# Weight preparation and key-value sums of a two-layer block, joined in one software pipeline

## What was changed

`prepare_weights` and the old `phase_kv` become one phase, written out without a loop as 44 steps. In a step each engine does one part of several tiles: tile t is measured by VectorE in step t, normalised in t+4, transposed by TensorE in t+5, copied by ScalarE in t+6, projected in t+7, biased in t+8, put through exp in t+9, finished in t+10 and summed in t+11. The rounding is cut into twelve pieces of at most 512 columns, now all on VectorE, each in two halves (scales, values) in two successive steps from step 6 to 29. The transposes of weights are 23 units, one a step from step 14 on, each copied out of PSUM by one instruction, which also multiplies by gamma where VectorE did so. The first rows, the key and value columns of the projection and their bias are loaded ahead of the other weights. VectorE adds the bias to the keys alone; that of the values is added to the sums at the end of a batch. The sums of a batch of 16 tiles stay in PSUM. GpSimd only raises the variance to the power of minus one half.

```diff
-def prepare_weights(nc, ctx, w, T):
+KV_LAST_LAG = 12
+ROUND_STEPS = (6, 8, 10, 12, 14, 16, 18, 20, 22, 24, 26, 28)
+TURN_FIRST = 14
+
+
+def phase_kv(nc, w, T, NT):
...
+        rounds = []
+        for which in ("gate", "up"):
+            for m, k, rows in ((0, 2, P), (2, 2, P), (4, 1, P), (full, 1, tail)):
+                rounds.append((which, nat[which][0:rows, m:m + k, :].rearrange("p m c -> p (m c)"), rows, k * C))
+        halves = ((0, HF // 2), (HF // 2, HF))
         for ch in range(CC):
+            for lo, hi in halves:
+                rounds.append(("down", nat["down"][:, ch, lo:hi], P, hi - lo))
+        assert len(rounds) == len(ROUND_STEPS)
+        GATE_DONE, UP_DONE, DOWN_DONE = 4, 8, 12
...
+        order = list(range(0, 4)) + list(range(12, 15)) + list(range(15, 19)) + list(range(4, 8)) + list(range(19, 23)) + list(range(8, 12))
...
+        unit_at = {step: [] for step in range(NT + KV_LAST_LAG)}
+        for n in range(len(order)):
+            unit_at[TURN_FIRST + n].append(n)
...
+            load_x(0)
+            by_rows(T["wqkv"][:, :, C:3 * C], w["Wqkv"][:, C:3 * C], C, wkv_loaded)
+            load_row(*T["rows"][0], bias_loaded)
+            load_x(1)
+            by_rows(nat["gate"], w["fp4_gate"], HF, gate_loaded)
+            by_rows(nat["up"], w["fp4_up"], HF, up_loaded)
+            load_x(2)
+            by_rows(nat["down"], w["fp4_down"], C, down_loaded)
+            load_x(3)
+            sp.dma_start(nat["w1l"][:, :], w["w1_l"]).then_inc(turn_loaded, 16)
+            by_rows(nat["w2l"], w["w2_l"], C, turn_loaded)
+            by_rows(nat["w1h"], w["w1_h"], 1024, turn_loaded)
+            load_x(4)
+            by_rows(nat["w2h"], w["w2_h"], C, turn_loaded)
+            load_x(5)
+            by_rows(T["wqkv"][:, :, 0:C], w["Wqkv"][:, 0:C], C, loaded)
+            by_rows(T["wg"], w["Wg"], C, loaded)
+            load_x(6)
+            by_rows(T["wu"], w["Wu"], C, loaded)
+            by_rows(T["wd"], w["Wd"], T["HG"], loaded)
+            load_x(7)
+            for row in T["rows"][1:]:
+                load_row(*row, loaded)
+            by_rows(T["wqkv1"][:, :, 0:3 * C], w["W_qkv1"], C, loaded)
+            by_rows(T["wproj"], w["W_proj"], C, loaded)
+            sp.wait_ge(loaded, 16 * (7 + len(T["rows"]) - 1))
...
+            def turn(t):
+                pe.wait_ge(xn_ready, t + 1)
+                after(pe, xT_copied, t - 1)
+                for ch in range(CC):
+                    last = pe.transpose(tp[t % 2][:, ch, :], xn[:, t % (2 * G), ch * P:(ch + 1) * P], T["ident"][:, :])
+                last.then_inc(turned, 1)
+
+            def project(t):
+                pe.wait_ge(xT_copied, t + 1)
+                after(pe, v_kept, t - 1)
+                for ch in range(CC):
+                    last = pe.matmul(mm[t % 2][:, :], xT[:, t % G, ch, :], T["wqkv"][:, ch, C:3 * C], start=ch == 0, stop=ch == CC - 1)
+                last.then_inc(kv_ready, 1)
+
+            def sums(t):
+                b, first, final = t // PER_BATCH, t % PER_BATCH == 0, t % PER_BATCH == PER_BATCH - 1
+                pe.wait_ge(kp_ready, t + 1)
+                pe.wait_ge(v_kept, t + 1)
+                if first:
+                    after(pe, sums_kept, b)
+                for m in range(CC):
+                    last = pe.matmul(acc[m][:, 0:C + 1], kp[:, t % G, m * P:(m + 1) * P], vb[:, t % G, :], start=first, stop=final)
+                last.then_inc(kv_summed, 1)
+
+            def turn_weights(n):
+                srcs, parts_out, _, _, need = units[order[n]]
+                pe.wait_ge(*need)
+                after(pe, weight_copied, n - 1)
+                for src, rows, at in srcs:
+                    last = pe.transpose(bank[n % 2][0:parts_out, at:at + rows], src, T["ident"][0:rows, 0:rows])
+                last.then_inc(weight_turned, 1)
+
+            pe.wait_ge(ident_set, 1)
+            pe.wait_ge(wkv_loaded, 16)
+            pe.wait_ge(const_set, 2)
+            for step in range(NT + KV_LAST_LAG):
+                if 0 <= step - 11 < NT:
+                    sums(step - 11)
+                if 0 <= step - 5 < NT:
+                    turn(step - 5)
+                for n in unit_at[step]:
+                    turn_weights(n)
+                if 0 <= step - 7 < NT:
+                    project(step - 7)
...
+            def copy_turn(t):
+                act.wait_ge(turned, t + 1)
+                after(act, kv_ready, t - G + 1)
+                act.copy(xT[:, t % G, :, :], tp[t % 2][:, :, :]).then_inc(xT_copied, 1)
+
+            def keep_v(t):
+                act.wait_ge(k_biased, t + 1)
+                after(act, kv_summed, t - G + 1)
+                act.copy(vb[:, t % G, 0:C], mm[t % 2][:, C:2 * C]).then_inc(v_kept, 1)
+
+            def exp(t):
+                act.wait_ge(k_biased, t + 1)
+                after(act, kp_ready, t - G + 1)
+                act.activation(ek[:, t % G, :], kb[:, t % G, :], ACT.Exp)
+                act.activation(rk[:, t % G, :], kb[:, t % G, :], ACT.Relu).then_inc(k_exp, 1)
+
+            def copy_weights(n):
+                _, parts_out, dst, factor, _ = units[order[n]]
+                cols = sum(rows for _, rows, _ in units[order[n]][0])
+                src = bank[n % 2][0:parts_out, 0:cols]
+                if len(dst.shape) == 3:
+                    src = src.rearrange("p (m c) -> p m c", c=C)
+                act.wait_ge(weight_turned, n + 1)
+                if factor is None:
+                    act.copy(dst, src).then_inc(weight_copied, 1)
+                else:
+                    act.wait_ge(col_loaded, 16 * k)
+                    act.activation(dst, src, ACT.Copy, scale=factor).then_inc(weight_copied, 1)
+
+            act.preload_act_table(ACT.Exp)
+            for step in range(NT + KV_LAST_LAG):
+                if 0 <= step - 6 < NT:
+                    copy_turn(step - 6)
+                if 0 <= step - 8 < NT:
+                    keep_v(step - 8)
+                if 0 <= step - 9 < NT:
+                    exp(step - 9)
+                for n in unit_at[step]:
+                    copy_weights(n)
...
-            o = Tally(pool_order)
-            for ch in range(CC):
-                pool.wait_ge(down_scaled, ch + 1)
-                src = nat["down"][:, ch, :]
-                fp4_values(o, pool, src, src, P, HF // BLOCK, dscale[:, ch, :], dinv[:, ch, :], dy, dm, step=dstep[:, :])
-                pool.wait_ge(o.sem, o.n)
-                pool.sem_inc(down_rounded, 1)
+            pool.wait_ge(const_set, 2)
+            for g in range(NG):
+                pool.wait_ge(var_ready, g + 1)
+                pool.tensor_tensor(T["rstd"][:, g * G:(g + 1) * G], ve[:, g % 2, :], T["minus_half"][:, 0:G], ALU.pow).then_inc(pow_ready, 1)
 
...
+            def stats(t):
+                if t % G == 0:
+                    dve.wait_ge(x_loaded[t // G], 16)
+                    dve.wait_ge(o.sem, o.n)
+                dve.bn_stats(st[:, t % (2 * G), :], T["x"][:, t, :]).then_inc(o.sem, o.one())
+
+            def variances(g):
+                dve.wait_ge(o.sem, o.n)
+                for t in range(g * G, (g + 1) * G):
+                    dve.bn_aggr(T["mv"][:, t, :], st[:, t % (2 * G), :]).then_inc(o.sem, o.one())
+                dve.wait_ge(o.sem, o.n)
+                after(dve, pow_ready, g - 1)
+                dve.tensor_scalar(ve[:, g % 2, :], T["mv"][:, g * G:(g + 1) * G, 1], LN_EPS, None, ALU.add).then_inc(var_ready, 1)
+
+            def normalise(t):
+                dve.wait_ge(pow_ready, t // G + 1)
+                after(dve, turned, t - 2 * G + 1)
+                dve.tensor_scalar(xn[:, t % (2 * G), :], T["x"][:, t, :], T["mv"][:, t, 0:1], T["rstd"][:, t:t + 1], ALU.subtract, ALU.mult).then_inc(xn_ready, 1)
+
+            def bias(t):
+                if t == 0:
+                    dve.wait_ge(bias_loaded, 16)
+                dve.wait_ge(kv_ready, t + 1)
+                after(dve, k_exp, t - G + 1)
+                dve.tensor_tensor(kb[:, t % G, :], mm[t % 2][:, 0:C], T["bkv"][:, 0:C], ALU.add).then_inc(k_biased, 1)
+
+            def finish_k(t):
+                dve.wait_ge(k_exp, t + 1)
+                after(dve, kv_summed, t - G + 1)
+                dve.scalar_tensor_tensor(kp[:, t % G, :], ek[:, t % G, :], 1.0, rk[:, t % G, :], ALU.min, ALU.add).then_inc(kp_ready, 1)
+
+            def keep_sums(b):
+
+                dve.wait_ge(kv_summed, (b + 1) * PER_BATCH)
+                for m in range(CC):
+                    dve.tensor_copy(T["kv"][:, b, m, C:C + 1], acc[m][:, C:C + 1]).then_inc(o.sem, o.one())
+                dve.wait_ge(o.sem, o.n)
+                for m in range(CC):
+                    dve.scalar_tensor_tensor(T["kv"][:, b, m, 0:C], T["bkv"][:, C:2 * C], T["kv"][:, b, m, C:C + 1], acc[m][:, 0:C], ALU.mult, ALU.add).then_inc(o.sem, o.one())
+                dve.wait_ge(o.sem, o.n)
+                dve.sem_inc(sums_kept, 1)
+
+            def round_weights(n, part):
```

(229 more changed lines are left out.)

107 lines of the change are left out of this document (8 added, 99 removed).

## The computation

```python
x = L0_attn_x
xn = _layernorm(x, axis=-1)
x = x + _L0_attn_ref(xn, ...) + _L0_ffn_ref(xn, w_gate, w_up, w_down)
...
# in _L0_attn_ref
qkv = jnp.einsum('bsd,de->bse', x, Wqkv) + bqkv
q, k, v = jnp.split(qkv, 3, axis=-1)
qp = jax.nn.elu(q) + 1.0
kp = jax.nn.elu(k) + 1.0
kv = jnp.einsum('bsd,bse->bde', kp, v)
num = jnp.einsum('bsd,bde->bse', qp, kv)
k_sum = jnp.sum(kp, axis=1)
den = jnp.einsum('bsd,bd->bs', qp, k_sum)[..., None]
...
# in _L0_ffn_ref; w_gate and w_up are (704, 256), w_down is (256, 704)
xb = x.reshape(shape[:-1] + (shape[-1] // BLOCK, BLOCK))
scale = jnp.max(jnp.abs(xb), axis=-1, keepdims=True) / 6.0
scale = jnp.maximum(scale, jnp.float32(1e-12))
xn = xb / scale
idx = jnp.searchsorted(_MID, jnp.abs(xn))
q = _GRID[idx] * jnp.sign(xn) * scale
```

## The kernel as it stood

| | |
|---|---|
| time, median of 3 runs | 2208.67 us (2208.66 to 2212.04) |
| the profiled execution | 2205.68 us, span 2203.9 us |
| TensorE (PE) busy | 1994.6 us, 91% of the span |
| VectorE (DVE) busy | 957.4 us, 43% |
| ScalarE (ACT) busy | 1398.5 us, 63% |
| GpSimd (POOL) busy | 322.8 us, 15% |
| mean granted clock of TensorE | 0.975 |

### One profiled run, no edit

How to read it: one execution, slowest core, us unless ns; L and a number is a source line. 1 busy time by engine, 2 the same in 40 slices (tenths; PEclk the granted TensorE clock), 3 DMA queues, 4 the chain that set the end, 5 groups by cost and what they waited for, 6 DMA issues and landing times. The chain is left out here.

```text
span 2203.9 us, 32126 instructions
## 1 busy us (share of the span) xinstructions
PE 1994.6 (91%) x10143; PEld 848.5 (38%) x10143; DVE 957.4 (43%) x2355; ACT 1398.5 (63%) x1965; POOL 322.8 (15%) x358
## 2 busy tenths in 40 slices
PE   1797999999999995778499999999999999999998
PEld 1454555555555553344222222222222222222237
DVE  8566777788788774777403332132000000000003
ACT  1332323323323330576599999999999999999962
POOL 6110131232133032344400000001000000000000
PEclk9898999999999998999699999999999999999999
DMA  6200000000000000132401101101110000010004
GB/s 198 67 0 1 1 0 0 0 0 0 0 0 0 0 0 17 41 122 96 143 17 30 30 16 29 30 24 36 35 29 15 29 29 26 17 29 29 15 1 163
DMA packets 59205, 72.50 MB, mean 33 GB/s; under 512 B 12814, under 2 KB 50616, under 8 KB 59128
## 3 DMA queue, kind: packets, MB, share of 16 engines
q1 hardware_dynamic: 52728, 67.55, 9.7%
q10 hardware_dynamic: 5824, 2.38, 0.5%
q0 software_dynamic: 576, 1.57, 0.2%
HBM read 45.38 MB, written 26.08 MB: 32 GB/s over the span
## 5 line engine op out<-in xcount | busy, mean ns | idle before, releaser
L1544 ACT ACTIVATE s_e<-s_sc 128x1024 f32<-128x1024 f32 (+1 forms) x1056 | 980.3, 1002 | 51.2 <-PE s_sc L1575 43.5
L1575 PE MATMUL s_sc<-s_q,s_k 99*128 99x512 bf16 x2048 | 535.9, 382 | 20.2 <-DMA s_q<-softmax_shift 18.3
L1587 PE MATMUL s_ob<-s_e,s_v 128*32 128x512 f32 x4096 | 545.5, 605 | 0.1
L1575 PEld LDWEIGHTS s_sc<-s_q,s_k 99*128 99x128 bf16 x2048 | 158.4, 98 | 527.1 <-ACT s_e L1544 391.2
L1699 DVE COPY s_o<-s_ob 128x512 f32<-128x512 f32 x32 | 22.1, 692 | 671.5 <-PE s_ob L1587 671.5
L1587 PEld LDWEIGHTS s_ob<-s_e,s_v 128*32 128x32 f32 x4096 | 80.6, 108 | 217.9 <-ACT s_e L1544 130.6
L730 ACT ACTIVATE m_th<-m_mm,t_bg 128x512 f32<-128x512 f32 (+1 forms) x48 | 33.0, 687 | 143.9 <-PE m_mm L654 143.9
L720 ACT ACTIVATE m_tf<-m_mm 128x352 f32<-128x352 f32 x64 | 29.7, 464 | 129.0 <-PE m_mm L621 128.9
L645 PE MATMUL m_out<-t_wdq,m_hqT 128*128 128x256 f32 (+1 forms) x384 | 94.4, 387 | 1.1 <-ACT m_hqT L677 1.1
L660 PE MATMUL m_out<-t_wd,m_hT 128*128 128x256 f32 (+1 forms) x384 | 94.5, 388 | 0.0
L621 PE MATMUL m_mm<-t_wgq,m_xqT 128*128 128x352 f32 x256 | 90.6, 477 | 3.8 <-DVEq L846 3.8
(11 more groups left out here) (312 smaller groups left out, 2564.3 us busy)
## 6 DMA issues: line engine op xcount, KB each, us to landing
qk_parts<-p_partsT SPq DMA_DIRECT2D x48, 256.0 KB, 3.0
s_q<-qk_parts SPq DMA_DIRECT2D x192, 64.0 KB
s_k<-qk_parts SPq DMA_DIRECT2D x192, 64.0 KB
t_x<-in_L_attn_x SPq DMA_DIRECT2D x8, 512.0 KB, 3.7
xn_rows<-p_xn SPq DMA_DIRECT2D x8, 512.0 KB, 3.0
x_rows<-t_x SPq DMA_DIRECT2D x8, 512.0 KB, 2.9
t_v<-x_rows SPq DMA_DIRECT2D x8, 512.0 KB, 8.2
out<-t_v SPq DMA_DIRECT2D x16, 256.0 KB, 2.3
```

The lines of the kernel that those rows point to most:

```text
L1544: act.activation(ex_of(s)[:, 0:n], sc[s % BANKS_][:, 0:n], ACT.Exp, scale=D ** -0.5).then_inc(S["exp_done"].sem, 1)
L1575: last = pe.matmul(sc[s % BANKS_][:, j * 512:(j + 1) * 512], ks[h][:, kt * P:(kt + 1) * P], qs[h][:, qc * 512:(qc + 1) * 512], start=True, ...
L1587: last = pe.matmul(ob[h][32 * qc:32 * qc + 32, :], vh[h][:, kt, :], ex_of(s)[:, j * 512:(j + 1) * 512], start=kt == 0, stop=kt == KT - 1)
```

## Measured

The kernel now needs 2.2% less time.

The changed kernel takes 2160.35 us (median of 4 runs, 2159.26 to 2163.05) against 2208.66 us: a ratio of 0.9782, 95% interval 0.9766 to 0.9797, 48.3 us less. Its profiled execution took 2160.37 us, with a span of 2158.6 us.

The account below looks back on a forecast made before the run. VectorE was taken to bound the rounding stage and TensorE the key-value sums; overlapped, 10 + 6 + 101 + 28 + 12 us make 157 against 179, 22 us of gain. Forecast 2187 us, 2172 to 2203 in 8 cases of 10.

Parts of the forecast that it names:

- the two stages would overlap: Ahead of the layers: VectorE-bound weight rounding and TensorE-bound key-value sums overlap, each step costing the slower engine's need; 22 us gain.
- 48 were forecast: Weight rounding: twelve rounding steps, all on VectorE, estimated at 3.2 to 5.0 us each by width, 48 us together.
- the sum that put the end of the last sums at 157 us: Merged stage: 10 us loads, 6 first steps, 101, 28 and a 12 us tail, 157 us against 179 before.
- until step 6: Start of the merged stage: 10 us until first rows and projection weights land, 6 us for the first steps.
- 24 steps with rounding: Steps 6 to 29 of the merged stage: some 4.1 us of VectorE each, summed as 4.2 each, 101 us.
- 7 steps behind them: Merged stage after the rounding steps: seven steps of 4.0 us, 28 us.
- the drain: End of the merged stage: a draining tail of 12 us.
- 1.85 us a tile: VectorE's key-value work: four passes of 256 columns at 0.42 us each, plus short ones estimated at 0.17.
- 3.3 us a tile: TensorE's key-value work: 32 tiles from about 65 us to near 179 us, some 3.3 us each.
- 0.5 for a weight unit: TensorE's weight transposes: 0.5 us for a unit of three, from 6.83 us for 41 transposes.
- The feared outcome: Merged stage: idle TensorE keeps granted clock at 0.66 and 0.74; steps 5.8 us, stage 215, kernel 2244 us; slower given 0.05.

## Review

### Why the prediction was too cautious by half: the mechanism held, every term of the sum was too large

**The main cause.** The kernel was forecast to become 22 us faster (2187 us, 2172 to 2203) and became 48.3 us faster (2160.35 us), because the rounding of weights on VectorE, which had kept TensorE waiting in a stage of its own, now runs inside the key-value steps. With all pieces of the changed kernel kept but the rounding and the weight transposes put ahead of the steps again, it took 2190.9 us: the overlap, with the load order that serves it, is worth 30.6 us. Some 5 us of this belong to the load order (in sequence VectorE waited 11.3 us for the first weight, where the old kernel waited 5.9), which leaves an estimated 25 us to the overlap alone. The remaining 17 us are there without overlap; nearly all of it is that the key-value steps, written out, take 96.0 us where the loop took 111.6, and 2.2 us the handover to the next phase.

**What held.** The prediction said that the two stages would overlap and that a step would cost what the slower engine needs in it. That is what is seen: in the steps that hold rounding VectorE was busy for 42.7 of 45.4 us (37.2 to 82.6 us), and with the rounding left out the 24 steps that had held it took 72.4 us instead of 90.3, TensorE ran nearly without a gap, and the kernel took 2142.4 us, 18 us less. Only in the last two of the 24 steps did TensorE set the pace, busy for all of 6.56 us (94.03 to 100.59). The passes of the twelve rounding pieces add up to 48.8 us; 48 were forecast.

**What failed: the size of the terms.** The step that failed is the sum that put the end of the last sums at 157 us; it was 132.2, 24.8 us earlier, and 10.7 us of that lie in the steps with rounding. All four terms of the sum were too large, and the handover to the next phase, which became 2.2 us shorter, was put at nothing:

| | forecast, us | measured, us |
|---|---|---|
| until step 6 | 16 | 10.3 |
| 24 steps with rounding | 101 (4.2 each) | 90.3 (3.76) |
| 7 steps behind them | 28 (4.0 each) | 22.3 (3.18) |
| the drain | 12 | 9.3 |

*Steps with rounding.* The forecast priced a step by VectorE's passes. Its own figures, 1.85 us a tile and 48 us of rounding over 24 steps, make 3.85 us, but it wrote 4.1 and added up 4.2: 8.4 us of padding that no row carried. It also counted a pass by its duration. The four passes of a tile do not wait for each other, and VectorE starts the next one before the last has ended. Its timeline in one step of the changed kernel (start, length):

```profile
63.22 0.42 DVE L380 TENSOR_TENSOR a_kb<-a_mm,t_bkv 128x256 f32<-128x256 f32 x1
63.56 0.42 DVE L385 SCALAR_TENSOR_TENSOR a_kp<-a_ek,a_rk 128x256 f32<-128x256 f32 x1
63.89 0.41 DVE L373 TENSOR_SCALAR a_xn<-t_x,t_mv,t_rstd 128x256 f32<-128x256 f32 x1
64.21 0.42 DVE L360 BATCH_NORM_STATS2 a_st<-t_x 128x6 f32<-128x256 f32 x1
64.74 0.41 DVE L54 TENSOR_REDUCE a_amax<-a_nat_up 64x16 f32<-64x256 f32 x1
65.18 0.17 DVE L56 TENSOR_SCALAR a_scale<-a_amax 64x16 f32<-64x16 f32 x1
```

Each of the four passes lasts some 0.42 us, but they start 0.33 us apart; the two rounding operations, of which the second waits for the first, start 0.44 us apart. With the short passes a tile costs about 1.6 us of VectorE and not 1.85: 6 us over 24 steps. Against these 14 us stand some 4 us that the forecast had left out: by the difference, waits and gaps between operations, 1.9 us of waits for TensorE and 1.1 for the first weight among them. The Trainium skill (Vector Engine (DVE) Microarchitecture Reference, section Measured stream behaviour on trn2) gives 1.0417 ns a column and about 75 ns an instruction after queue overlap, by which 256 columns are estimated at 342 ns; the trace agrees, with its 0.33 us. Another page of the Trainium skill (VectorE: DVE Perf Modes, section The DRAIN you can't avoid) says that the next operation does not start until the pipe is empty, but that one which is not held starts earlier; these passes do start earlier, 0.33 us apart at a duration of 0.42.

*Steps behind the rounding, and the drain.* TensorE was put at 3.3 us a tile, which is 92% of the old stage (taken as 65 to 179 us) over 32 tiles, and 0.5 for a weight unit; the sum then took 4.0 instead of 3.8. The old rate held the old loop's waits. From 80.30 to 172.33 us it ran seven groups of four tiles, 13.15 us each; in each TensorE waited 1.14 us for VectorE, and 92% of a group is 3.0 us a tile. The same work back to back takes 2.81 us, the distance of 34.37 and 37.18 us in the changed kernel's steps without a weight unit. A unit of four transposes costs 0.43 us more (3.24 us a step, 100.59 to 103.83), where 0.5 had been taken for three. The 12 us of the drain came from no row; with two projections and the sums of six tiles left it took 9.3.

*The start.* Ten microseconds were forecast until the first rows and the projection weights were in, and six, from no row, for the first steps. VectorE began at 5.45 us, on the first rows, TensorE at 9.26, and step 6 at 10.30. That start counts: with the three weights (2.16 MB) loaded ahead of the first rows, the kernel took 2166.9 us, 6.5 us more.

**What did not come.** The feared outcome was a granted clock that stays near the 0.66 and 0.74 of the old rounding stage. It was 0.94 in 10.3 to 37.2 us and 1.00 in 37.2 to 82.6; TensorE, though paced by VectorE, was busy for 21.0 of 26.9 and 40.9 of 45.4 us there. In 82.6 to 94.0, around one long wait, it was 0.85. (For that outcome the forecast gave a stage of 215 us; 31 steps of its 5.8 us with its other terms make 208.) The time of VectorE lost beside GpSimd's rounding was real too (a pass of 256 columns took 1.49 us instead of 0.42), and could have been the main gain, but with that rounding moved to VectorE in the old kernel the time was 2206.2 us, 0.9995 of before (0.9985 to 1.0004). The Trainium skill (SBUF — State Buffer, section SBUF: two separate sides) describes a port pair that a GpSimd operation, or a VectorE operation with two inputs in SBUF such as this pass, locks for a whole instruction; the stretching agrees with that.

**What stays open.** Of the 15.6 us that the key-value steps gained, the seven groups of the old loop account for 13.4 (13.15 us for four tiles against four times 2.81). Whether this came of the written-out order, with its distance of one step between hand-overs, or of the shorter bias pass (256 columns instead of 512) was not taken apart; nor was the handover's 2.2 us.

### What to carry to other kernels

When two stages in sequence are bound by different engines, price the merged stage by the busier engine, step by step. For instructions that do not wait for each other, take the distance between starts in the timeline, and not mean durations or the rate of the old loop: the distance shows what the engine needs, the duration adds its overlap with the next instruction, and the old rate adds the old waits. Add up the terms as the rows give them, without a margin in each; of the 24.8 us by which this sum was too long, 9.8 were margins on the steps that no row carried. A merged stage still begins with its first load, so order the loads by the first step that needs them.
